# A graph-attention edge loop on Trainium2: a new order of VectorE's accumulations within a block

## The diff under test

The eight accumulations of a block are spread over VectorE's slot: each now has one other instruction between it and the next, and the load of the registers with the tile numbers comes first in the slot. The first two accumulations now stand ahead of the upper `reduce`, one behind each multiply; the last one stands alone ahead of the last `reduce`. Nothing else is changed, on VectorE or on another engine.

```diff
-                dve.wait_ge(prob_ready, b + 1)
-                weigh(0)
-                if more:
-                    multiply(b + 1, t1, q1, 2)
-                    multiply(b + 1, t1, q1, 3)
                 dve.wait_ge(tiles_in[q], 16 * turn + 16)
                 dve.sem_inc(dve_go, 1)
                 tile = nc.values_load_multi_w_load_instructions(
                     tiles[0:1, q, :], engines=[DVE], min_val=0, max_val=T_TILES - 1,
                     skip_runtime_bounds_check_because="a count of at most T_TILES - 1 comparisons")[1]
+                dve.wait_ge(prob_ready, b + 1)
+                weigh(0)
+                if more:
+                    multiply(b + 1, t1, q1, 2)
+                accumulate(0)
+                if more:
+                    multiply(b + 1, t1, q1, 3)
+                accumulate(1)
                 if more:
                     reduce(b + 1, 1)
-                accumulate(0)
+                accumulate(2)
                 weigh(1)
-                accumulate(1)
-                accumulate(2)
+                accumulate(3)
                 if more:
                     scan_forward(b + 1, t1, q1)
-                accumulate(3)
+                accumulate(4)
                 if more:
                     scan_back(b + 1, q1, True)
+                accumulate(5)
                 if more2:
                     multiply(b + 2, t2, q2, 0)
-                accumulate(4)
+                accumulate(6)
                 if more2:
                     multiply(b + 2, t2, q2, 1)
-                for j in range(5, BLK):
-                    accumulate(j)
+                accumulate(7)
                 if more2:
                     reduce(b + 2, 0)
```

## The program it belongs to

```python
def mhsa(h, edge_bias, src, dst, Wq, Wk, Wv, Wp, bp):
    Q, K, V = ((h @ W).reshape(N, 8, 32) for W in (Wq, Wk, Wv))
    score = einsum('ehd,ehd->eh', K[src], Q[dst]) / sqrt(32) + edge_bias
    m = segment_max(score, dst)
    ex = exp(score - m[dst])
    denom = segment_sum(ex, dst)
    out = segment_sum((ex / denom[dst])[:, :, None] * V[src], dst)
    return out.reshape(N, 256) @ Wp + bp

def layer(h, ...):
    h1 = layer_norm(h + mhsa(h, ...), ln1_g, ln1_b)
    return layer_norm(h1 + gelu(h1 @ W1 + b1) @ W2 + b2, ln2_g, ln2_b)

x = layernorm(x + layer(x, ...))          # without scale and shift
```

## Where the time went without the edit

| | |
|---|---|
| median of 3 runs | 1922.48 us |
| the profiled execution | 1921.11 us, its span 1919.4 us |
| busy over the span | TensorE 89%, VectorE 87%, GpSimd 61%, ScalarE 50% |
| accumulation (L980), 880 of them | 421 ns each |
| one multiply (L932), 440 of them | 672 ns each |
| reduce (L941), 220 of them | 1220 ns each |
| weigh (L969), 220 of them | 1250 ns each |

### One profiled run, no edit

The page is one execution under the profiler, slowest core; times in us unless marked ns, Lnnn a source line. Parts: engine busy times, 40 slices in busy tenths (PEclk is TensorE's granted clock), DMA queues, the critical chain, the costliest instruction groups (busy, mean ns, idle before and its releaser), DMA issues. The chain is left out here.

```text
span 1919.4 us, 47668 instructions
## 1 busy us (share of the span) xinstructions
PE 1699.0 (89%) x10610; PEld 1245.4 (65%) x10610; DVE 1674.4 (87%) x3245; ACT 964.7 (50%) x2351; POOL 1167.1 (61%) x1253
## 2 busy tenths in 40 slices
PE   7968999898999899898998899898825999999997
PEld 5865555555555555555555555565513999999997
DVE  5578999999999999999999999999964788888886
ACT  5554445555555545555455545555431556555554
POOL 3157667776776776776776776776422455555554
PEclk9988999999999999999999999999965999999999
DMA  8727667777777777777777777777573111111110
GB/s 276 234 66 208 186 189 192 194 195 194 192 194 194 195 191 194 194 195 194 192 194 193 194 192 194 193 193 195 142 205 86 35 47 49 43 46 49 45 44 25
DMA packets 145167, 299.07 MB, mean 156 GB/s; under 512 B 39713, under 2 KB 77326, under 8 KB 145133
## 3 DMA queue, kind: packets, MB, share of 16 engines
q0 software_dynamic: 71920, 238.95, 45.3%
q1 hardware_dynamic: 70789, 57.92, 10.2%
q10 hardware_dynamic: 2424, 1.79, 0.3%
HBM read 266.96 MB, written 31.62 MB: 156 GB/s over the span
## 5 line engine op out<-in xcount | busy, mean ns | idle before, releaser
L609 POOL DMA_INDIRECT b_kv<-d_kv,b_idx x880 | 882.2, 1003 | 367.5 <-issue 253.8
L783 PE MATMUL b_o_ps<-b_xw,b_sum_w 128*128 128x264 f32 x1760 | 543.0, 412 | 123.0 <-DVE b_xw L969 61.5
L783 PEld LDWEIGHTS b_o_ps<-b_xw,b_sum_w 128*128 128x128 f32 x1760 | 281.5, 189 | 286.7 <-ACT b_lanes L877 237.3
L877 ACT ACTIVATE b_lanes<-b_o_ps 32x264 f32<-32x264 f32 x880 | 291.4, 376 | 271.6 <-DVE t_acc L980 263.5
L980 DVE TENSOR_TENSOR t_acc<-t_acc,b_o_ps 128x264 f32 x880 | 370.4, 421 | 59.2 <-DVE t_acc L980 26.0
L727 PE MATMUL b_q_ps<-q_parts,b_pick_t 128*128 x2640 | 350.8, 277 | 2.5 <-DVE b_prod L932 2.4
L932 DVE TENSOR_TENSOR b_prod<-b_kv,b_q_ps 128x512 f32<-128x512 f32 x440 | 286.4, 672 | 13.2 <-DMA b_kv<-d_kv,b_idx 9.1
L727 PEld LDWEIGHTS b_q_ps<-q_parts,b_pick_t 128*128 128x128 bf16 x2640 | 243.0, 99 | 68.9 <-issue 4.0
L941 DVE TENSOR_REDUCE b_score<-b_prod 128x32 f32<-128x1024 f32 x220 | 268.4, 1220 | 10.6 <-PE b_turn_ps L770 1.3
L969 DVE TENSOR_TENSOR b_xw<-b_kv,b_prob 128x1056 f32<-128x1056 f32 x220 | 275.0, 1250 | 0.0
L848 ACT ACTIVATE b_pick_t<-b_hot_ps,b_one 128x512 bf16<-128x512 f32 x220 | 151.2, 687 | 109.4 <-PE b_hot_ps L747 106.8
(11 more groups left out here) (217 smaller groups left out, 2164.7 us busy)
## 6 DMA issues: line engine op xcount, KB each, us to landing
b_kv<-d_kv,b_idx POOLq DMA_INDIRECT x880
d_kv<-a_kvst SPq DMA_DIRECT2D x48, 260.0 KB, 4.4
n_t_in<-d_t SPq DMA_DIRECT2D x50, 128.9 KB
n_x_in<-in_x SPq DMA_DIRECT2D x50, 125.0 KB
out<-n_res SPq DMA_DIRECT2D x50, 125.0 KB
d_t<-t_acc SPq DMA_DIRECT2D x1, 5775.0 KB
a_raw<-in_xT SPq DMA_DIRECT2D x9, 640.0 KB, 6.3
b_lanes<-d_nq SPq DMA_DIRECT2D x111, 32.2 KB
```

The costliest lines, as they stand in the source:

```text
L609: nc.gpsimd.indirect_dma_start(out=kv[:, q * BLK + j, :], out_offset=None, in_=dram["kv"], in_offset=bass.IndirectOffsetOnAxis(ap=idx[:, q ...
L783: nc.tensor.matmul(o_ps[j % 4][:, 0:XC], sum_w[:, j * P:(j + 1) * P], xw[:, j, :], start=True, stop=True).then_inc(sum_made, 1)
L877: nc.scalar.activation(lanes[96:P, j, :], o_ps[j % 4][96:P, 0:XC], ACT.Copy).then_inc(cut_copied, 1)
```

## A guess before measuring

TensorE's path was taken to bound upper to last reduce, VectorE alone the rest. The upper reduce 1.0 us later, less 0.15 us, nets 0.85 us a block, 91 us over about 107 blocks: 2012 us, range 1985 to 2030.

## Timing with the edit

Run time went up by 6.2%.

The changed kernel takes 2043.74 us, the median of 4 runs (2043.03 to 2045.07), beside 1923.26 us for the kernel before: 1.0624 times its time, 95% interval 1.0605 to 1.0642. The forecast of slower held. The time lies above the range of 1985 to 2030 us.

A forecast was written before the change was run, and what follows sets the result against it.

The forecast's parts named there:

- The forecast of slower: Whole kernel: chance 0.88 of slower, 0.07 of faster and 0.05 of a time within 0.2%.
- The main cause: Last reduce to next upper reduce: two added accumulations start that reduce 1.0 us later, net 0.85 us a block.
- TensorE's path: Upper reduce's end to last reduce: scores, sums, one-hots, cut copies and differences keep their 6.54 us, so VectorE's saving is lost.
- The sum: Ahead of the first accumulation: starts at 830.57, takes 0.71 us and ends at 831.28, so the accumulation starts from 831.35.
- TensorE gave 0.26 us back: At the turned scores: TensorE, no longer behind its own sums, may take them up 0.15 us sooner.
- Closing the gaps between neighbouring accumulations: Upper reduce to last reduce on VectorE: gaps of up to 0.21 us close but become a wait for the differences.
- A first step: Head of VectorE's slot: loading the registers first should hide behind the last reduce; no cost was put on it.
- A second step: TensorE's clock: the prediction does not mention it and has no term for it.
- the stretch from the last reduce to the upper one: Between blocks: VectorE alone sets the pace there, and the change adds two accumulations to it.

## Review

### Why the prediction was wrong in size, and right in direction and main cause

**The main cause was forecast, and its size was right.** The prediction said that TensorE's path sets the time from the upper reduce to the last one, so that VectorE's saving there is lost, and that the two accumulations put ahead of the upper reduce are paid in full but for a small part; it reckoned 0.85 us a block. With those two accumulations alone moved ahead in the kernel before, the common block distance went from 11.38 to 12.24 us, 0.86 us more, and in the whole changed kernel to 12.25 us, 0.87 us more. Over 109 block distances that is 95 us of the 120 us: this is the main cause. Within it, the upper reduce came 1.13 us later after the first weigh (1.0 us was forecast): 0.48 us of it is the wait of the first accumulation for its sum, and the rest the two instructions themselves. The sum was reckoned too short: the accumulation started 0.95 us after TensorE began the sums (821.14 to 822.09), and not 0.78 us. TensorE gave 0.26 us back (0.15 us was forecast).

**Closing the gaps between neighbouring accumulations was worth nothing, as forecast, but the new wait does not come from it.** The prediction let the 0.21 us gaps that close become a wait for the differences. The changed kernel does wait 0.42 us for them ahead of the last reduce. But with the two accumulations put ahead and the rest left as before, neighbours side by side, that wait is 0.42 us as well. There the last accumulation even waits 0.42 us for its own sum, and in both it ends 0.42 us ahead of the last reduce (830.44 and 830.86 us; 833.24 and 833.66 us). In both it starts some 0.85 us after TensorE begins the last sum (829.15 to 830.01 us; 831.96 to 832.81 us). So the wait comes with the two accumulations that left this stretch, and the last one is tied to TensorE's last sum, whether the others are spread or not. With the registers loaded at the same place in both, the order without the spread took 2051.4 us (one run) and the one with it 2051.3 us.

**A first step failed: the load of the registers, put first, was to hide behind the last reduce.** It does so in two blocks of three and not at a turn of the loop, the jump back to its start. The load's rows on VectorE's queue in the changed kernel, the first at a turn and the second not (duration in ns, then the start):

```profile
L984 DVEq TENSOR_LOAD <-b_tiles x1: 595/595/595, 831.5 to 831.5; - x1
```

```profile
L984 DVEq TENSOR_LOAD <-b_tiles x1: 597/597/597, 843.6 to 843.6; - x1
```

The last reduces ahead of them start at 830.86 and 843.46. At a turn the load starts 0.6 us after that, elsewhere 0.1 us, and at the turn it ends at 832.1 us, when the reduce has ended; the weigh then starts at 832.34, after VectorE idled 0.26 us. Why the load starts later at a turn no run shows. In the kernel before, the load stood behind two multiplies, and a turn cost nothing that can be seen. The distance at a turn is 12.58 us instead of 12.24 us, so 34 such blocks cost 12 us. With the early load alone put into the kernel before, its turns cost 0.34 us as well (11.72 beside 11.38 us). The Trainium skill's DMA: Bandwidth & Descriptors, in its section on latency and other measured facts, gives a floor of about 600 ns for a `tensor_load`; the 595 and 597 ns here agree.

**A second step failed, and it is the one that decides: TensorE's clock was put at nothing, without a reason.** In 19 blocks of the changed kernel the granted clock is 0.50, the lower of its two levels, 1.2 GHz instead of 2.4 GHz, for some 3.4 us. The windows of such a stretch, and the rows at it:

```profile
805.00:806.00 1.00, 1.00 (x9) 0.82 0.74 225
806.00:807.00 1.00, 1.00 (x6) 0.50 0.76 200
...
809.00:810.00 1.00, 1.00 (x5) 0.97 0.08 4
```

```profile
805.60 2.73 PE L727 MATMUL b_q_ps<-q_parts,b_pick_t 128*128 x12
...
809.85 0.43 DVE L980 TENSOR_TENSOR t_acc<-t_acc,b_o_ps 128x264 f32 x1 [1.42 <-PE b_o_ps L783]
```

The twelve products that pick Q take 2.73 us instead of 1.49 us, TensorE comes late to the first sums, and the first accumulation waits 1.42 us instead of 0.48 us: 0.94 us, which is the 13.18 us block. Nineteen of them make 18 us. Where the register load stays behind a multiply and costs nothing, the clock takes more: with the two accumulations put ahead and nothing else, 40 blocks were about 13.16 us long, some 37 us, and the kernel took 2051.4 us (one run), also above the range. The kernel before has falls too, but in this trace none from 262 us to the end of the loop: from 600 to 800 us its granted clock is 1.00, and the changed kernel's is 0.98. The Trainium skill's TensorE: Matmul & The Clock Gate names the same two levels, in its part on the clock gate, and ties them to how busy the engine has been.

The three terms are 95, 12 and 18 us; less some 3 us that slow blocks at the head of the loop before take, they make 122 us, beside 120.4 us measured over the loop. By this sum, an estimate, the changed kernel without the 18 us of the clock would take some 2026 us, inside the forecast range of 1985 to 2030 us; without the 12 us of the load, some 2032 us, still outside; and without both, 1922 + 95 = 2017 us. No run is free of the falls and has the two accumulations ahead.

**What makes the clock fall is open.** The reading that lay nearest, that TensorE's new wait of 0.79 us for the reduced scores lets it fall, was tested and fell: in the changed kernel with the registers loaded later, filling this wait with three idle products in each block left the falls, 40 beside 38, and the time, 2052.3 us beside 2051.3 us. Nor is what TensorE does right before a fall enough to bring one. In the stretch that ends at the fall at 805.60 us, the changed kernel's TensorE was busy 2.86 us of 3.40 us in 17 instructions; in the stretch of the same instructions of the kernel before it was the same, and no fall followed (the changed kernel first):

```profile
802.20:805.60 3.40, 2.86 (x17) 1.00 0.78 202
```

```profile
824.80:828.20 3.40, 2.86 (x17) 1.00 0.70 196
```

What the runs do show is that the count of falls changes when small shifts change the length of some or all blocks: the changed kernel has 19 blocks with one, the same order with the load moved has 38, and the early load alone brought 30 slow blocks into the kernel before, whose time went to 1963.7 us though the load itself cost 12 us. That the length is what decides is not shown.

**VectorE did not set the stretch from the last reduce to the upper one alone, as was said.** TensorE's first sums run beside it, and TensorE takes up the turned scores only behind them. With one accumulation put ahead of the upper reduce, where its sum was ready, the kernel took 0.9996 times its time before (0.9965 to 1.0027): the upper reduce came 0.22 us later and the turned scores no later, since TensorE was still at its own sums. About the first quarter of a microsecond was free, and what the second accumulation and the wait for the sum added beyond it cost: 1.13 us less 0.26 us is the 0.87 us. How much of it a second accumulation costs without the wait was not run.

### What to carry to other kernels

An instruction's place is worth what the path through it has to spare. Of the two stretches of this loop one was TensorE's, where a tighter order on VectorE bought nothing; the other had a quarter of a microsecond of slack, into which one accumulation fitted (the reduce came 0.22 us later and no time was lost), while two with a wait of 0.48 us for a fresh result far exceeded it. Before moving an instruction ahead, look up when its operand is made. When a new wait appears, compare it with a run that has only part of the change, before it is put down to the other part. And read the distances of all blocks and the granted clock beside them, and not one typical block: here shifts of under a microsecond a block came with 19 to 40 stretches at half of TensorE's clock.

### What was not expected of the hardware

The clock of TensorE fell at nearly equal distances, 75.1 us in the changed kernel, and twice as often (37.5 us, now and then 13.7 us) once the register load was moved, with TensorE's program left as it was. A register load of 0.6 us, hidden in the straight part of a loop, showed at its turn with 0.34 us.
